# A causal attention stage whose small products are moved to other beats, and whose row maxima are split into three bf16 parts in another way

## The chip, the cores and the metric

The kernel runs on one core of one Trainium2 chip. The metric is the device time of one execution in microseconds (us), as the median of several runs.

## What is computed

The input is 8 sequences of 1024 tokens of 256 features. A first layer does causal attention with 16 heads of 16 features, gated and sharpened; a second one does local attention in windows of 128 tokens plus a routed attention over chosen tokens. The change is in the first layer alone:

```python
xn = (x - mu) / jnp.sqrt(var + 1e-06) * ln_g + ln_b
qkv = (xn @ w_qkv.T + b_qkv).reshape(b, s, 3, NH, HD).transpose(2, 0, 3, 1, 4)
q, k, v = qkv[0], qkv[1], qkv[2]
scores = jnp.einsum('bhqd,bhkd->bhqk', q, k) * scale
scores = jnp.where(causal, scores, -jnp.inf)
probs = jax.nn.softmax(scores / TEMP, axis=-1)
gate = jnp.clip(jax.nn.sigmoid(xn @ w_ent.T + b_ent), 0.1, 2.0)
probs = probs * gate[:, None, None, :, 0]
out = jnp.einsum('bhqk,bhkd->bhqd', probs, v).transpose(0, 2, 1, 3).reshape(b, s, h)
attn = (out @ w_out.T + b_out) * 0.1
x = layernorm(x + attn)
```

## The kernel before

**Units and beats.** The causal stage is written by hand for each engine, with semaphores between them. Its work is 16 units: for each of the 8 batches b one unit for the first 8 heads (hg = 0) and one for the last 8 (hg = 1), u = 2b + hg. A unit is a step of 96 beats (`BEATS`). In each beat TensorE does one product of scores with queries on the partitions (`S`, L879, into one of three banks of `psS`) and one of scores with keys on the partitions (`T`, L888, into one of three banks of `psT`, with a mask product at L891 on the diagonal). VectorE takes the row maximum of each `S` product into `m2` (L660 with the mask, L663 without). ScalarE takes the exponential of each `T` product into `pf` (L569). Every eight beats TensorE multiplies two times four blocks of `pf` by the values `vx` (L860). A queue of SyncE (SP) issues the transfers, GpSimd (POOL) does a few elementwise steps.

**Two passes over a unit.** The row maxima must be known before the exponentials, as they enter the `T` product as three extra rows of `qs`. So the `S` products run ahead: beat n of a step does the `S` product of the next unit from beat `SHIFT` on, and of its own unit before that (`score_at`). The maxima of four heads (half a unit) are reduced over chunks, negated and split into three bf16 parts that add up to them (`maxima`, L609: five stages, one in each beat, each of which waits for the one before it): the reduction to `mn`, a cast to `mp[:, 0]`, the rest `mr`, a cast of the rest to `mp[:, 1]`, and the last rest `mp[:, 2]`. TensorE turns `mp` (L803, task "m0" for the first half, "m1" for the second), VectorE copies it out (L631), SP writes it to DRAM and reads it back into `qs` (L374, L377).

**Small products.** Every other product of TensorE is a task with a slot, that is the number of the beat behind whose two score products it stands: "xt" turns the normalized input, "pj" projects queries and keys (four a unit: two halves of the tokens, each for q and k), "v" projects the values, "ot" turns a chunk of attention output, "at" turns the collected output `AO`, "y" is the output projection. They all write the one bank `psM`, so a task waits until the task before it has been read out of the bank by VectorE or ScalarE (`task_before`, `need(pe, *prev)` at L799). The readers stand in fixed beats too, one or two behind the slot; "pj", "v" and "y" spread over two beats. A product "S" waits for the maximum of three beats ago (L878), since `psS` has three banks.

**Where a slot shows elsewhere.** The queue of SP follows the beats: `parts_out` writes the projected queries and keys of a token half to DRAM in the beats of `PARTS_OUT`, `stacks(half)` reads them back for four heads in 12 transfers of 128 KB (L366, L368), `stacks(0)` in beat 48 and `stacks(1)` behind the last beat. `parts_out` of the first half first waits until the stacks of the unit before have landed (L349). `stacks(0)` of a unit is needed when its `S` products begin in beat `SHIFT` of the next step, `stacks(1)` 48 beats later. GpSimd adds the bias to the residual `xres` (L451) in beat 20 of a step with hg = 0, as soon as `xres` has landed, and computes the third part of the projections (L478) five beats behind a "pj" slot.

```python
        SHIFT = 32
        M1_SLOT = 37
        PJ_SLOT = {0: (23, 28, 33, 39), 1: (9, 15, 20, 26)}
        OT_SLOT = {0: {45: 3, 61: 0, 89: 1, 92: 2}, 1: {32: 3, 58: 0, 61: 1, 84: 2}}
        M0_CHAIN, M1_CHAIN = BEATS // 2 + 1 + SHIFT, SHIFT
...
                        need(pe, mx, BEATS * us + ns + 1 - 3)
```

Of the kernel before, what the change touches and what calls it, by code (L numbers as in the profile page):

```python
# [54 lines left out]
def causal_attention(nc, x, ln_g, ln_b, w_qkvT, b_qkv, w_ent, b_ent, w_outT, b_out, toks_in, stat_dram, part_dram, x1_dram, scol, ident):  # L55

    with ExitStack() as ctx:
# [181 lines left out]
        def evac_of(kind, b, hg, k):  # L239

            u = 2 * b + hg
            if kind == "at":
                return at_out, 4 * (b - 1) + k + 1
# [13 lines left out]

        def chunk_no(u, k):

            return 4 * u + k if k < 3 else 4 * (u - 1) + 3  # L260

        def tasks(b, hg, mid):
# [6 lines left out]
            if f["epi"]:  # L269
                out.update({s: ("at", k) for k, s in enumerate(AT_SLOT)})  # L270
                out.update({s: ("y", k) for k, s in enumerate(Y_SLOT)})
            if f["vals"]:
                out.update({s: ("v", k) for k, s in enumerate(V_SLOT)})
# [41 lines left out]
        def _(sp):  # L315
# [23 lines left out]
            def step(b, hg, mid):  # L339
# [40 lines left out]
                if hg == 0 and (mid or 0 <= b + 2 < B):  # L380
# [6 lines left out]
                for n in range(BEATS):  # L387
# [4 lines left out]
                    if f["proj"] and n == BEATS // 2:  # L392
# [8 lines left out]
                if f["proj"]:  # L401
                    if not mid and (b, hg) == (-1, 0):
                        need(sp, stk[0][0], 192)
                    stacks(1)

# [4 lines left out]
        def _(pool):  # L410
# [26 lines left out]
            def step(b, hg, mid):  # L437
                f = flags(b, hg, mid)
                u = 2 * b + hg
                for n in range(BEATS):  # L440
                    if not mid and (b, hg, n) == (-1, 0, 46):
# [58 lines left out]
        def _(act):  # L500
# [3 lines left out]
            def step(b, hg, mid):  # L504
                f = flags(b, hg, mid)
                u = 2 * b + hg
                for n in range(BEATS):
# [39 lines left out]
                    if f["epi"] and n - 1 in AT_SLOT:  # L547
                        k = AT_SLOT.index(n - 1)
                        kt, half = divmod(k, 2)
                        need(act, at_ps, 4 * (b - 1) + k + 1)  # L550
# [23 lines left out]
        def _(v):  # L574
# [30 lines left out]
            def step(b, hg, mid):  # L605
# [1630 lines left out]
```

## Time and profile before

| what | value |
|---|---|
| median of three runs | 2583.6 us |
| the three runs | 2574.8, 2583.6, 2585.59 us |
| the profiled execution's own time | 2573.22 us |
| its span, first to last instruction | 2571.5 us |
| TensorE busy | 2328.3 us, 91% of the span |
| VectorE busy | 1836.2 us, 71% |
| ScalarE busy | 1464.4 us, 57% |
| GpSimd busy | 639.5 us, 25% |
| mean granted clock of TensorE | 0.974 of full speed |

The causal stage is the first half of the span, up to about 1390 us; the full units of it lie between 95.5 and 1311 us. A row of the profile names the line of the code, the engine, and out<-in by the program's tiles. "Idle before" is the time that the engine had nothing to do just before such an instruction, and behind the arrow stands what ended that wait. A busy TensorE is not one at its peak, since its products overlap.

### The profile page before, as it was taken

How to read it: one execution, taken by the hardware profiler on the slowest of the kernel's cores; microseconds unless marked ns; L12 is line 12 of the kernel's file. 1: busy time of each engine (PE TensorE's matmuls, PEld its weight loads, DVE VectorE, ACT ScalarE, POOL GpSimd, SP SyncE). 2: the span in 40 equal slices, each digit the busy share in tenths (PEclk: the TensorE clock that was granted, in tenths of full speed). 3: DMA queues.
4: the chain of work that ended last, by engine and by line, in shares of the span. 5: the costliest groups of instructions: out<-in, count | busy, mean ns of one | idle time of the engine just before them, and what ended most of it. 6: DMA issues, size and time to landing. Idle time of an engine off the chain costs nothing. (4 is left out here: it accounts for less than half of the span.)

```text
span 2571.5 us, 42696 instructions
## 1 busy us (share of the span) xinstructions
PE 2328.3 (91%) x14763; PEld 1285.7 (50%) x14763; DVE 1836.2 (71%) x5284; ACT 1464.4 (57%) x3272; POOL 639.5 (25%) x559
## 2 busy tenths in 40 slices
PE   5899999999999999999895999999999987999994
PEld 2345444444444444445442566666666654555552
DVE  4878777887878878877763567676667863477676
ACT  2365666666666666666573466666664223565552
POOL 4101212211212112131022122221212135345613
PEclk8899999999999999999997999999999998999997
DMA  7543444425344353434213000000000003333324
GB/s 131 104 76 56 99 78 79 80 52 108 76 76 83 61 109 68 67 74 70 44 35 107 25 17 9 17 9 17 9 17 9 1 11 101 91 84 89 92 55 90
DMA packets 138565, 159.17 MB, mean 62 GB/s; under 512 B 23218, under 2 KB 108637, under 8 KB 138256
## 3 DMA queue, kind: packets, MB, share of 16 engines
q1 hardware_dynamic: 128560, 140.09, 27.2%
q0 software_dynamic: 9216, 14.78, 3.0%
q8 instruction: 119, 1.95, 0.3%
q10 hardware_dynamic: 576, 1.57, 0.2%
q14 instruction: 94, 0.77, 0.1%
HBM read 105.18 MB, written 61.74 MB: 65 GB/s over the span
## 5 line engine op out<-in xcount | busy, mean ns | idle before, releaser
L569 ACT ACTIVATE pf<-psT 128x512 f32<-128x512 f32 (+3 forms) x1536 | 672.4, 497 | 390.2 <-PE psT L891 297.2
L660 DVE CUSTOM_DVE_ANT_0 psS<-psS,mask_qk 128x128 f32<-128x128 f32 (+3 forms) x1024 | 495.4, 500 | 208.6 <-PE psS L879 205.7
L879 PE MATMUL psS<-ks,qs 96*128 96x512 bf16 (+3 forms) x1536 | 504.5, 332 | 33.8 <-DVE m L660 15.6
L888 PE MATMUL psT<-qs,ks 99*128 99x512 bf16 (+3 forms) x1536 | 491.8, 328 | 9.6 <-ACT pf L569 8.1
L663 DVE TENSOR_REDUCE m<-psS 128x1 f32<-128x512 f32 x512 | 350.3, 684 | 48.2 <-PE psS L879 45.5
L860 PE MATMUL psO<-pf,vx 128*32 128x512 f32 (+3 forms) x3072 | 292.9, 499 | 0.0
L879 PEld LDWEIGHTS psS<-ks,qs 96*128 96x128 bf16 x1536 | 150.1, 98 | 266.1 <-issue 93.9
L1428 POOL TENSOR_TENSOR l_pn<-l_pr,l_rs 128x1024 f32<-128x1024 f32 x64 | 121.3, 1896 | 549.3 <-DVE l_rs L1657 549.2
L891 PE MATMUL psT<-mask_kq,ident_b 128*128 128x128 bf16 x1024 | 223.6, 220 | 0.0
L888 PEld LDWEIGHTS psT<-qs,ks 99*128 99x128 bf16 x1536 | 150.7, 98 | 115.6 <-ACT pf L569 68.6
L1395 POOL DMA_INDIRECT chosen_scratch<-h_xb,rowT x128 | 128.5, 1004 | 120.2 <-DVE h_xb L1833 74.6
L860 PEld LDWEIGHTS psO<-pf,vx 128*32 128x32 f32 x3072 | 80.7, 110 | 135.0 <-issue 78.7
L660 DVE DVE_READ_ACCUMULATOR2_ANT m<- 128x1 f32 x1024 | 144.1, 141 | 0.0
L835 PE MATMUL psM<-xnT,wqk 128*128 128x512 f32 x244 | 131.9, 626 | 10.6 <-DVE rest L725 10.6
L1849 DVE TENSOR_REDUCE h_nm<-h_psS 128x1 f32<-128x512 f32 x128 | 82.3, 684 | 75.0 <-PE h_psS L2108 75.0
L1502 ACT ACTIVATE l_pT<-l_psP 128x512 f32<-128x512 f32 x128 | 69.5, 595 | 114.9 <-PE l_psP L1997 113.7
L891 PEld LDWEIGHTS psT<-mask_kq,ident_b 128*128 128x128 bf16 x1024 | 101.1, 99 | 62.8 <-issue 1.8
L2040 PE MATMUL l_psYZ<-l_wo,l_aT 128*128 128x256 f32 x512 | 126.0, 390 | 4.7 <-DVE l_aT L1790 4.2
L1645 DVE TENSOR_REDUCE l_nmax<-l_psS 128x8 f32<-128x1024 f32 x64 | 78.3, 1223 | 65.7 <-PE l_psS L1964 65.7
L1952 PE MATMUL l_psX<-l_xhT,l_wq 128*128 128x512 f32 x256 | 122.2, 612 | 3.0 <-DVE l_xhT L1641 3.0
L1952 PE MATMUL l_psX<-l_xhT,l_wkv 128*128 128x512 f32 x256 | 123.1, 605 | 0.0
L2040 PEld LDWEIGHTS l_psYZ<-l_wo,l_aT 128*128 128x128 f32 x512 | 97.8, 194 | 49.8 <-issue 21.5
(281 smaller groups left out, 4080.6 us busy)
## 6 DMA issues: line engine op xcount, KB each, us to landing
qs<-part_scratch SPq DMA_DIRECT2D x192, 128.0 KB, 6.2
ks<-part_scratch SPq DMA_DIRECT2D x192, 128.0 KB, 6.7
part_scratch<-qp SPq DMA_DIRECT2D x32, 384.0 KB, 2.6
part_scratch<-kp SPq DMA_DIRECT2D x32, 384.0 KB, 3.4
xin<-in_L_attn_x_dram SPq DMA_DIRECT2D x8, 1024.0 KB, 12.5
xres<-in_L_attn_x_dram SPq DMA_DIRECT2D x8, 1024.0 KB, 15.3
x_scratch<-xn SPq DMA_DIRECT2D x32, 256.0 KB, 2.1
l_xu<-x_scratch SPq DMA_DIRECT2D x16, 512.0 KB, 3.9
```

The source lines that it names most:

```text
L569: act.activation(pf[:, m % RING, h, 0:w], psT[:, n % 3, 0:w], ACT.Exp, scale=SCALE).then_inc(ex, 1)
L660: v.tensor_tensor_reduce(out=psS[:, ns % 3, 0:w], in0=psS[:, ns % 3, 0:w], in1=mask_qk[:, 512 - w:512], scale=1.0, scalar=-3e38, op0=ALU.a ...
L663: v.tensor_reduce(m2[:, i, j, c:c + 1], psS[:, ns % 3, 0:w], AX.X, ALU.max).then_inc(mx, 1)
L835: last = pe.matmul(to, wqk[:, part, col:col + P], xnT[:, part, 512 * half:512 * half + 512], start=part == 0, stop=part == 1)
L860: last = pe.matmul(psO[VP * h:VP * h + VP, a - 512 * c:512], vx[g][:, j, 4 * qd + h, :], pf[:, pm % RING, h, 0:w], start=j == 0, stop=j == ...
L879: pe.matmul(psS[:, ns % 3, 0:w], qs[g1][0:QK_ROWS, i, P * j:P * j + P], ks[g1][0:QK_ROWS, i, a:a + w], start=True, stop=True).then_inc(sc, 1)
L888: last = pe.matmul(psT[:, n % 3, 0:w], ks[hg][:, i, P * j:P * j + P], qs[hg][:, i, a:a + w], start=True, stop=not diag)
L891: last = pe.matmul(psT[:, n % 3, 0:P], ident_b[:], mask_kq[:], start=False, stop=True)
L1395: pool.indirect_dma_start(out=chosen[b][:, :], out_offset=bass.IndirectOffsetOnAxis(ap=rowT[:, at:at + 1], axis=0), in_=xb[b % 2][:, c, :] ...
L1428: pool.tensor_tensor(pn[:], l_pr[:], l_rs[:, 1, :].unsqueeze(2).to_broadcast([P, FH, P]), ALU.mult).then_inc(s_n, 1)
L1952: last = pe.matmul(out, lhs, rhs, start=kt == 0, stop=kt == KT - 1)
L2040: last = pe.matmul(psY, l_aT[:, ft, :], lw_o[:, ft, :], start=ft == 0, stop=ft == FT - 1)
```

## The change

All slots get new numbers, so that on TensorE at least four beats lie between one task of `psM` and the next, over both units of a batch. "pj" of the units with hg = 0 moves from the beats 23 to 39 to the beats 65 to 87. Two of the four "at" tasks move into the unit with hg = 1 (slots 2 and 88), the other two to the slots 2 and 27. "y" moves from 66 to 81 up to 37 to 56. The score products run four beats further ahead (`SHIFT` 28). In the split of the maxima a second reduction writes the first part straight as bf16, and the second part is the difference of `mn` and the first part, written as bf16: two reductions in one beat, two subtractions in the next, one in the third, and a wait only between these groups. It stands in the beats 29 to 31 for "m1" (slot 33, before: 32 to 36 and slot 37), and 77 to 79 for "m0" (slot 83, before: 81 to 85 and slot 87). On SP, `stacks(0)` of a step with hg = 0 goes from beat 48 to the end of the step, where `stacks(1)` follows it, and `parts_out` stands in the beats 78 and 95; in the first step the load of the second input moves behind the stacks.

```diff
-        SHIFT = 32
-        M1_SLOT = 37
-        XT_SLOT = (9, 12, 15, 18)
-        PJ_SLOT = {0: (23, 28, 33, 39), 1: (9, 15, 20, 26)}
-        AT_SLOT = (48, 51, 55, 58)
-        Y_SLOT = (66, 71, 76, 81)
-        V_SLOT = (40, 44, 49, 55, 65, 71, 76, 81)
-        GATE_SLOT, VX0_SLOT, VX1_SLOT = 58, 66, 10
-        OT_SLOT = {0: {45: 3, 61: 0, 89: 1, 92: 2}, 1: {32: 3, 58: 0, 61: 1, 84: 2}}
-        M0_SLOT = {0: 87, 1: 87}
-        M0_CHAIN, M1_CHAIN = BEATS // 2 + 1 + SHIFT, SHIFT
-        PARTS_OUT = {0: (35, 45), 1: (22, 33)}
+        SHIFT = 28
+        M1_SLOT = 33
+        XT_SLOT = (6, 15, 19, 23)
+        PJ_SLOT = {0: (65, 70, 79, 87), 1: (6, 15, 20, 25)}
+        AT_SLOT = {0: {2: 2, 27: 3}, 1: {2: 0, 88: 1}}
+        Y_SLOT = (37, 46, 51, 56)
+        V_SLOT = (29, 37, 41, 46, 55, 64, 69, 78)
+        GATE_SLOT, VX0_SLOT, VX1_SLOT = 49, 53, 10
+        OT_SLOT = {0: {10: 3, 42: 0, 61: 1, 75: 2}, 1: {11: 3, 51: 0, 60: 1, 74: 2}}
+        M0_SLOT = {0: 83, 1: 83}
+        M0_CHAIN, M1_CHAIN = BEATS // 2 + 1 + SHIFT, SHIFT + 1
+        CHAIN = {0: (0, 1), 1: (2, 3), 2: (4,)}
+        PARTS_OUT = {0: (78, 95), 1: (23, 36)}
...
-                    if f["proj"] and n == BEATS // 2:
+                    if f["proj"] and hg == 1 and n == BEATS // 2:
                         stacks(0)
...
                 if f["proj"]:
-                    if not mid and (b, hg) == (-1, 0):
-                        need(sp, stk[0][0], 192)
+                    if hg == 0:
+                        stacks(0)
                     stacks(1)
...
-                    need(v, m_chain, e + stage)
+                    every_chunk = m2[:, 4 * half:4 * half + 4, :, :].rearrange("p h t c -> p (h t) c")
                     if stage == 0:
+                        need(v, m_chain, e)
                         need(v, mx, BEATS * uu + BEATS // 2 * (half + 1))
                         need(v, m_ps, 2 * uu + half)
-                        last = v.tensor_reduce(mn[:], m2[:, 4 * half:4 * half + 4, :, :].rearrange("p h t c -> p (h t) c"),
-                                               AX.X, ALU.max, negate=True)
+                        last = v.tensor_reduce(mn[:], every_chunk, AX.X, ALU.max, negate=True)
                     elif stage == 1:
-                        last = v.tensor_copy(mp[:, 0, :], mn[:])
+                        last = v.tensor_reduce(mp[:, 0, :], every_chunk, AX.X, ALU.max, negate=True)
                     elif stage == 2:
+                        need(v, m_chain, e + 2)
                         last = v.tensor_tensor(mr[:], mn[:], mp[:, 0, :], ALU.subtract)
                     elif stage == 3:
-                        last = v.tensor_copy(mp[:, 1, :], mr[:])
+                        last = v.tensor_tensor(mp[:, 1, :], mn[:], mp[:, 0, :], ALU.subtract)
                     else:
+                        need(v, m_chain, e + 4)
                         last = v.tensor_tensor(mp[:, 2, :], mr[:], mp[:, 1, :], ALU.subtract)
...
-                        elif k == 0:
-                            need(pe, o_out, 4 * u)
+                        else:
+                            need(pe, o_out, 4 * (2 * b if hg else 2 * b - 1) + 3 + half)
```

The order of the instructions shows what the new numbers do. First TensorE at the end of a unit with hg = 0, the third of the attention, between the task "ot" of chunk 1 and the next task. Before:

```order
L817 MATMUL psM<-ident,oT 128x128 x4
L879 MATMUL psS<-ks,qs 128x512
L888 MATMUL psT<-qs,ks 128x256
L891 MATMUL psT<-mask_kq,ident_b 128x128
L879 MATMUL psS<-ks,qs 128x512
L888 MATMUL psT<-qs,ks 128x256
L891 MATMUL psT<-mask_kq,ident_b 128x128
L879 MATMUL psS<-ks,qs 128x128
L888 MATMUL psT<-qs,ks 128x128
L891 MATMUL psT<-mask_kq,ident_b 128x128
L817 MATMUL psM<-ident,oT 128x128 x4
```

Now, from the task "ot" of chunk 2 in beat 75 to the task "pj" (L849) in beat 79 of the same unit:

```order
L831 MATMUL psM<-ident,oT 128x128 x4
L893 MATMUL psS<-ks,qs 128x128
L902 MATMUL psT<-qs,ks 128x512
L893 MATMUL psS<-ks,qs 128x256
L902 MATMUL psT<-qs,ks 128x512
L893 MATMUL psS<-ks,qs 128x384
L902 MATMUL psT<-qs,ks 128x512
L874 MATMUL psO<-pf,vx 32x512 x8
L893 MATMUL psS<-ks,qs 128x512
L902 MATMUL psT<-qs,ks 128x512
L849 MATMUL psM<-xnT,wqk 128x512
```

Three pairs of score products stood between the two tasks, now it is four, with the products by the values among them.

Second, VectorE at the split of the maxima for "m1" in a unit with hg = 1. L660 (now L672) is a masked row maximum of two rows, L663 (now L675) one without a mask. Before, from the first cast on (the reduction to `mn` stands one row maximum ahead of it):

```order
L619 CAST mp<-mn 128x32
L660 ISA psS,m<-psS,mask_qk 128x384
L660 ISA m 128x1
L649 TENSOR_TENSOR AO<-psM,orec 128x4x64
L621 TENSOR_TENSOR mr<-mn,mp 128x32
L660 ISA psS,m<-psS,mask_qk 128x512
L660 ISA m 128x1
L623 CAST mp<-mr 128x32
L663 TENSOR_REDUCE m<-psS 128x1
L625 TENSOR_TENSOR mp<-mr,mp 128x32
```

Now:

```order
L627 TENSOR_REDUCE mn<-m 128x32
L629 TENSOR_REDUCE mp<-m 128x32
L672 ISA psS,m<-psS,mask_qk 128x384
L672 ISA m 128x1
L632 TENSOR_TENSOR mr<-mn,mp 128x32
L634 TENSOR_TENSOR mp<-mn,mp 128x32
L672 ISA psS,m<-psS,mask_qk 128x512
L672 ISA m 128x1
L637 TENSOR_TENSOR mp<-mr,mp 128x32
```

Four row maxima lay between the reduction to `mn` and the last stage, now two do, and both casts have become other operations.

Third, the queue of SP in a unit with hg = 0, from the loads of the input and the residual on. Before:

```order
L383 DMA xin<-in_L_attn_x_dram 128x8x256
L386 DMA xres<-in_L_attn_x_dram 128x8x256
L351 DMA part_scratch<-qp 128x3x512
L352 DMA part_scratch<-kp 128x3x512
L374 DMA max_scratch<-mt 96x128
L377 DMA qs<-max_scratch 3x4096
L351 DMA part_scratch<-qp 128x3x512
L352 DMA part_scratch<-kp 128x3x512
L366 DMA qs<-part_scratch 16x4x1024
```

Now:

```order
L389 DMA xin<-in_L_attn_x_dram 128x8x256
L392 DMA xres<-in_L_attn_x_dram 128x8x256
L380 DMA max_scratch<-mt 96x128
L383 DMA qs<-max_scratch 3x4096
L405 DMA x_scratch<-xn 128x2x256 x4
L357 DMA part_scratch<-qp 128x3x512
L358 DMA part_scratch<-kp 128x3x512
L380 DMA max_scratch<-mt 96x128
L383 DMA qs<-max_scratch 3x4096
L357 DMA part_scratch<-qp 128x3x512
L358 DMA part_scratch<-kp 128x3x512
L372 DMA qs<-part_scratch 16x4x1024
```

The projected parts now leave behind the results of the batch before and behind the maxima of both halves, and all 24 reads of the stacks follow them at the end of the step.

## Rows read from the trace of the kernel before

**Rows 1.** Windows: us, busy us of PE, PEld, DVE, ACT, POOL, clock, DMA.
```profile
416.60:499.70 83.10, 76.42 (x548) 39.54 (x546) 65.98 (x221) 58.19 (x149) 24.60 (x22) 1.00 0.50 97
499.70:579.40 79.70, 73.60 (x548) 37.91 (x546) 64.04 (x223) 49.51 (x113) 8.36 (x7) 1.00 0.40 62
95.50:1311.00 1215.50, 1117.39 (x8092) 570.24 (x8090) 962.04 (x3218) 795.64 (x1919) 228.87 (x201) 0.99 0.43 75
```

**Rows 2.** Groups by line on PE, 95.5 to 1311: busy, mean ns | idle before.
```profile
L879 PE MATMUL psS<-ks,qs 96*128 96x512 bf16 (+3 forms) x1441 | 471.9, 330 | 21.4 <-DVE m L660 9.5 <-DVE m L663 9.4 <-DMA qs<-max_scratch 0.9
L888 PE MATMUL psT<-qs,ks 99*128 99x512 bf16 (+3 forms) x1441 | 462.5, 328 | 6.3 <-ACT pf L569 6.3
...
L835 PE MATMUL psM<-xnT,wqk 128*128 128x512 f32 x224 | 118.5, 610 | 0.0
L826 PE MATMUL psM<-wv,xnT 128*128 128x129 f32 (+1 forms) x448 | 73.3, 286 | 2.7 <-DVE vx L698 2.7
L842 PE MATMUL psM<-wo,AOT 128*128 128x256 f32 x224 | 58.2, 382 | 0.0
L817 PE MATMUL psM<-ident,oT 128*128 128x128 f32 x236 | 38.0, 284 | 35.5 <-DVE AO L649 18.7 <-DVE vst L703 8.8 <-DVE mt L631 5.4
L812 PE MATMUL psM<-ident,AO 128*128 128x128 f32 x112 | 17.4, 278 | 6.2 <-DVE AO L649 4.3 <-ACT AOT L551 1.9
L812 PE MATMUL psM<-ident,xn 128*128 128x128 f32 x112 | 17.2, 276 | 1.6 <-ACT xnT L529 1.6
L803 PE MATMUL psM<-ident_b,mp 128*96 128x128 bf16 x30 | 6.8, 228 | 24.5 <-DVE mp L625 24.5
```

**Rows 3.** Timeline of PE in the units 4 and 5: start, us, what [idle before].
```profile
446.07 0.23 PE L803 MATMUL psM<-ident_b,mp 128*96 128x128 bf16 x1 [1.33 <-DVE mp L625]
...
534.72 0.71 PE L826 MATMUL psM<-wv,xnT 128*128 128x129 f32 x4 [0.38 <-DVE vx L698]
...
548.82 0.66 PE L817 MATMUL psM<-ident,oT 128*128 128x128 f32 x4 [1.22 <-DVE AO L649]
...
569.72 0.65 PE L817 MATMUL psM<-ident,oT 128*128 128x128 f32 x4 [1.38 <-DVE vst L703]
```

**Rows 4.** Window in the second half of unit 5, same columns as rows 1.
```profile
550.00:573.00 23.00, 20.78 (x157) 10.52 (x150) 20.47 (x79) 13.29 (x26) 2.66 (x3) 1.00 0.12 13
```

**Rows 5.** Stages of the split by source line: ns min/median/max.
```profile
L616 DVE TENSOR_REDUCE mn<-m x32: 206/214/220, 83.0 to 1331.1; 128x32 f32<-128x64 f32 x32
...
L619 DVE CAST mp<-mn x32: 116/176/3095, 83.9 to 1331.4; 128x32 bf16<-128x32 f32 x32
...
L621 DVE TENSOR_TENSOR mr<-mn,mp x32: 178/185/734, 84.9 to 1331.8; 128x32 f32<-128x32 f32 x32
```

**Rows 6.** Timeline of POOL, DVE and PE in unit 14.
```profile
1251.41 4.51 POOL L451 TENSOR_TENSOR xres<-xres,bo 128x2048 f32<-128x2048 f32 x1 [13.63 <-DMA xres<-in_L_attn_x_dram]
...
1252.87 3.10 DVE L619 CAST mp<-mn 128x32 bf16<-128x32 f32 x1
...
1256.55 0.23 PE L879 MATMUL psS<-ks,qs 96*128 96x128 bf16 x1 [2.65 <-DVE m L660]
```

**Rows 7.** Timeline of POOL in unit 4.
```profile
437.58 4.53 POOL L451 TENSOR_TENSOR xres<-xres,bo 128x2048 f32<-128x2048 f32 x1 [15.51 <-DMA xres<-in_L_attn_x_dram]
```

**Rows 8.** Clock: sum of the four half-rate windows of the stage, and PE in unit 2.
```profile
sum 17.00, PE 16.24 PEld 5.15 DVE 5.61 ACT 4.47 POOL 2.46; mean PE 4.06 PEld 1.29 DVE 1.40 ACT 1.12 POOL 0.61
...
278.93 0.31 PE L803 MATMUL psM<-ident_b,mp 128*96 128x128 bf16 x1 [2.20 <-DVE mp L625]
```

**Rows 9.** SP queue: stacks of the first step, parts and stacks in unit 4.
```profile
35.42 0.33 SPq L366 DMA_DIRECT2D qs<-part_scratch  x1
...
50.79 0.30 SPq L366 DMA_DIRECT2D qs<-part_scratch  x1
...
454.68 0.38 SPq L351 DMA_DIRECT2D part_scratch<-qp  x1
...
458.97 0.33 SPq L366 DMA_DIRECT2D qs<-part_scratch  x1
```

More of the change, by code:

```diff
@@ L242, in evac_of @@
             if kind == "at":
-                return at_out, 4 * (b - 1) + k + 1
+                return at_out, at_no(b, hg, k)
             if kind == "v":
@@ L256, in evac_of, with at_no @@
             return y_sum, 4 * (b - 1) + k + 1
+        def at_no(b, hg, k):
+            return 4 * (b if hg else b - 1) + k + 1
         def chunk_no(u, k):
@@ L269, in tasks @@
             if f["epi"]:
-                out.update({s: ("at", k) for k, s in enumerate(AT_SLOT)})
                 out.update({s: ("y", k) for k, s in enumerate(Y_SLOT)})
+            if f["main"] if hg else f["epi"]:
+                out.update({s: ("at", k) for s, k in AT_SLOT[hg].items()})
             if f["vals"]:
@@ L378, in maxima @@
                                  stat_dram[half].rearrange("(c h t) k -> c h (t k)", c=PARTS, h=4)).then_inc(m_in, 16)
-                if hg == 0 and (mid or 0 <= b + 2 < B):
+                if hg == 0 and (mid or 0 <= b < B - 2):
                     need(sp, xn_ready, NT * (b + 2))
@@ L401, in step @@
                 if f["proj"]:
-                    if not mid and (b, hg) == (-1, 0):
-                        need(sp, stk[0][0], 192)
+                    if hg == 0:
+                        stacks(0)
                     stacks(1)
+                if (b, hg) == (-1, 0):
+                    sp.wait_ge(stk[0][0], 192)
+                    need(sp, xn_ready, NT)
+                    sp.dma_start(xin[:], x[1].rearrange("(t p) n -> p t n", p=P)).then_inc(x_in, 16)
             every_step(sp, step)
@@ L440, in step @@
                 for n in range(BEATS):
-                    if not mid and (b, hg, n) == (-1, 0, 46):
+                    if not mid and (b, hg, n) == (-1, 0, 94):
                         need(pool, pj_lo, 4)
@@ L546, in step @@
                                        ACT.Copy).then_inc(pj_mid, 1)
-                    if f["epi"] and n - 1 in AT_SLOT:
-                        k = AT_SLOT.index(n - 1)
+                    if (f["main"] if hg else f["epi"]) and n - 1 in AT_SLOT[hg]:
+                        k = AT_SLOT[hg][n - 1]
                         kt, half = divmod(k, 2)
-                        need(act, at_ps, 4 * (b - 1) + k + 1)
+                        need(act, at_ps, at_no(b, hg, k))
                         act.activation(AOT[:, kt, 512 * half:512 * half + 512], bank_of("at", b, hg, k), ACT.Copy).then_inc(at_out, 1)
@@ L667, in step @@
                         chunk_out(OT_SLOT[hg][n - 2])
-                    if f["main"] and 0 <= n - M1_CHAIN <= 4:
-                        maxima(u, 1, n - M1_CHAIN)
+                    if f["main"] and n - M1_CHAIN in CHAIN:
+                        for stage in CHAIN[n - M1_CHAIN]:
+                            maxima(u, 1, stage)
                     if f["main"] and n == M1_SLOT + 1:
                         maxima_out(u, 1)
-                    if f["ahead"] and 0 <= n - M0_CHAIN <= 4:
-                        maxima(u + 1, 0, n - M0_CHAIN)
+                    if f["ahead"] and n - M0_CHAIN in CHAIN:
+                        for stage in CHAIN[n - M0_CHAIN]:
+                            maxima(u + 1, 0, stage)
                     if f["ahead"] and n == M0_SLOT[hg] + 1:
```

## The prediction

> **What bounds the kernel now.** I read the windows first. Inside the causal stage TensorE is busy for 1117.4 of 1215.5 us, VectorE for 962.0, ScalarE for 795.6 [rows 1]. So TensorE sets the pace, and what can be won without taking work from it is its idle time, 98.1 us. A unit with hg = 0 takes 83.1 us with 76.4 busy, one with hg = 1 79.7 with 73.6 [rows 1]; a pair holds 12.8 us of idle time, and this repeats over 7.5 pairs. Second come the groups by line, for what ended these waits [rows 2]. 24.5 us are the "m" tasks waiting for the split of the maxima. 46.0 us (35.5 + 6.2 + 1.6 + 2.7) are tasks waiting until `psM` has been read out. 21.4 us are `S` products waiting for a row maximum, 6.3 us `T` products waiting for an exponential. Third, the timeline says at which distance the waits for `psM` arise: a task three beats behind the one before waits 1.22 and 1.38 us (slots 61 and 84 of unit 5), a task four beats behind it 0.38 us (slot 44) [rows 3]; the task in slot 65, also four beats behind the one before, has no wait.
>
> The change leaves the products of TensorE as they are, and nothing outside the causal stage is touched. So the sum is over waits, by one profiled execution of 2573.2 us.
>
> **Waits for `psM`: 29 us less.** Before, six distances per pair are two or three beats with VectorE emptying the bank (45 to 48, 87 to 89, 89 to 92, 55 to 58, 58 to 61, 81 to 84); now none is under four. About eleven distances per pair are exactly four with VectorE behind them. Their price is between 0 and 0.38 us; I take 0.2, about the middle: 11 x 0.2 = 2.2 us a pair, 17 us in 7.5 pairs, from 46. Bounds: 11 x 0.38 leaves 31 us (15 less), none leaves 0 (46 less).
>
> **But VectorE is nearly full in one stretch: 4 us given back.** In the second half of a unit with hg = 1 it is busy 20.5 of 23 us, TensorE 20.8 [rows 4]. The moments and the normalization stay in the beats 62 to 85 there. A wait like the 1.38 us of slot 84 is then taken up by an `S` product that waits for its maximum. Half of the 8.8 us that `vst` ended [rows 2] comes back: +4.4. The other waits for maxima behind crowded slots shrink by about 3, those for exponentials by 2: -5.
>
> **The split, without what GpSimd does to it: 18 us less.** TensorE waits 24.5 us over 30 "m" tasks. For "m1" the last stage now stands two beats ahead of the slot instead of one, for "m0" four instead of two. A beat is 83.1 / 96 = 0.87 us, an average "m1" wait some 1.4, so about 0.4 is left, 15 x 0.4 = 6 us, and nothing at "m0". The stages themselves: a reduction takes 206 to 220 ns in all 32 cases, the cast it replaces 116 to 3095 [rows 5]. The rules of the Trainium skill speak against this swap: "VectorE: DVE Perf Modes", section "Rules for kernel authors", calls `tensor_reduce` the slowest operation of that engine and tells to expect no fast mode. The fastest cast does beat the reduction by 0.09 us, but 32 x 0.09 = 3 us of an engine with idle time moves no end here, and the slow casts decide.
>
> **What GpSimd does to it: 17 us more.** The cast of 3.10 us in unit 14 began at 1252.87 and ended at 1255.97, 0.05 us after GpSimd's bias addition on `xres` (1251.41 + 4.51 = 1255.92), and TensorE stood 2.65 us for it [rows 6]. So a cast that meets a running GpSimd operation is held until that ends. A subtraction is no safer: `mr` has 185 ns as its median and 734 as its worst [rows 5], while no reduction is ever long. The change drops the casts but has three subtractions instead of two, and it moves them in time. Where do they meet `xres` now? In unit 4 the addition runs from 437.58 to 442.11 [rows 7], that is 21.0 to 25.5 us behind the start of the unit at 416.60; it is set by the landing of the transfer, which the change doesn't move, as the stacks, `xin` and `xres` leave at the same place. Slot 37 came at 446.07, +29.5 [rows 3]. Slot 33 comes earlier by the wait itself (1.3), other idle time (0.6), three "pj" tasks (118.5 / 56 = 2.1 each, 6.3) [rows 2], four beats ((1117.4 - 329 of small products) / 1441 = 0.55 each, 2.2), and later by two "at" and one "ot" (17.4 / 28 = 0.6 each, 1.8): +20.9, with the last subtraction a few tenths before. My error here is about 1 us. So in most units with hg = 0 and an epilogue (7 of them: u = 2, 4, ... 14) the last subtraction, now in beat 31, meets an addition that runs until +25.5, and TensorE stands 3.5 to 4 us at slot 33. Taking 3.7 us in 4.5 of 7 units: 17 us. Bounds: 0 (all subtractions get through just before) and 7 x 4 = 28.
>
> **The clock: nothing.** TensorE ran at 1.2 instead of 2.4 GHz for 17.0 us of the stage in four pieces; behind the 2.20 us wait for "m1" of unit 2 the product takes 0.31 us where it takes 0.23 at full rate [rows 3, 8]. Half of that time is lost, 8.5 us. Shorter waits would give it back (bound: 8.5 less), but four to five waits of 3.7 us, each with one such piece (17.0 / 4 = 4.3 us), cost 2 each, 9. I set 0.
>
> **Start and end: nothing.** Four more `S` products run before the first exponential: 4 x 0.6 = +2.4. Two of the last batch's four "at" tasks are done before the last step: -2.
>
> **The queue of SP: nothing, with a cover to name.** The stacks of a unit with hg = 0 now all leave at the end of the step, and must be there by beat 28 (first half) and 76. Parts leave 38.1 us into unit 4 (454.68 - 416.60), 7 beats of 0.83 behind slot 39 at beat 46, and the first stack 4.3 us later [rows 9]. From slot 87: parts at beat 94, stacks 2 us into the next step, a half landed 50.79 - 35.42 = 15.4 us later [rows 9]: +17.4, against beat 28 at 28 x 0.83 = 23 us. The second half lands by +33 at most. Behind it on SP wait `parts_out` of beat 23 and then the maxima of "m1", ready some 4 us later: +37, against beat 48 at +40. Margins of 5 and 3 us; if they were gone, TensorE would wait.
>
> **Sum:** -29 + 4.4 - 5 - 18 + 17 + 0 = -31, and the wait of 2.65 us behind the long cast of unit 14 is gone too, in part: -33. 2573.2 - 33 = 2540. The profiled execution is 1.6 us faster than the fastest of the three runs and 10.4 below their median; from the median the same sum gives 2551. I forecast **2545 us**, between the two and nearer to the profile.
>
> **Rivals.**
> - *The subtractions get through* before the addition on `xres` begins. For: +20.9 against +21.0 is a near thing. Against: idle time that stays shifts slot 33 later, into the addition. It gives 2545 - 17 - 5 of the clock = 2523 us. Chance 0.27.
> - *VectorE becomes the bound.* For: 20.5 of 23 us in one stretch [rows 4], 962 of 1215 overall. Then of the 46 us only 20 go, the rest turns up as `S` products waiting for maxima: 2545 + 18 = 2563 us, faster by less than 1%. Against: over a pair it has 33 us to spare, and the bank has three places. Chance 0.15.
> - *The stacks come late*, slower than before: SP is held in beat 23 by transfers issued only at the end of the step before, and "m1" arrives late at beat 48 of each unit with hg = 1. Seven such units; the 38 us of gain are used up when each waits 5.5 us, that is when the second bundle of 12 takes not 15.4 but over 24 us; at 28 us it would give 2545 + 7 x 9 = 2608 us. Against: the bundle took 15.4 us without competition, and nothing else of size is queued there. Chance 0.06.
> - *The change doesn't spread the waits*: excluded for the slots, which the order of instructions shows.
>
> **How the numbers follow.** My forecast has the chance 0.52. The range reaches from 2510 (the first rival with its bounds, 13 us more) to 2573 (the second with 10 us of spread of the runs). About 0.5%, 13 us, is what a measurement can tell from no change: faster means under 2570.7. That takes in my case, the first rival and most of the second: 0.83. Within 0.5%: 0.10. Slower: 0.07.
>
> **What would show it.** Waits for `psM` fall from 46 to some 18 us, and at distance four are 0 to 0.4 us. "m1" tasks of units with hg = 0 wait 3 to 4 us, with a subtraction of 3 to 4 us in VectorE's timeline that ends with the addition on `xres`; those of units with hg = 1 wait under 0.5 us, "m0" none. SP's stacks land before beat 28. Wrong would be: waits for maxima that rise above 35 us, stacks or `qs<-max_scratch` ending waits of TensorE, or no subtraction longer than 1 us.

## The result and the profile after

The change makes the kernel slower: the median is 2599.0 us (11 runs, 2590.9 to 2605.4) against 2578.7 us before (11 runs beside it, 2572.4 to 2585.6). The ratio is 1.0081, with a 95% interval of 1.0067 to 1.0095. Forecast were 2545 us and a range up to 2573. One run of a kernel below, e1_gate, was taken in a slower state (granted clock 0.931, 2602.3 us): without it that kernel's median is 2564.6 us and not 2566.8, and its ratio leaves it out.

The profiled execution has a span of 2594.0 us (2571.5 before). First the windows of a unit with hg = 0, of one with hg = 1 and of the whole causal stage, with the columns of rows 1:
```profile
414.55:505.25 90.70, 80.03 (x539) 39.86 (x538) 67.59 (x219) 57.22 (x146) 24.66 (x22) 0.96 0.31 68
505.25:584.00 78.75, 75.60 (x556) 38.78 (x554) 63.69 (x221) 49.98 (x114) 8.36 (x7) 1.00 0.60 87
94.80:1330.00 1235.20, 1139.23 (x8067) 573.99 (x8066) 961.72 (x3214) 791.54 (x1917) 229.48 (x201) 0.98 0.43 74
```
Against [rows 1], the unit with hg = 1 is 1.0 us shorter and the one with hg = 0 is 7.6 us longer. The first row's granted clock is 0.96: part of it ran at the lower level. The starts of the units repeat it: units 1 to 14, seven pairs, take 1165.0 us instead of 1142.1, which is all of the 22.5 us. Those with hg = 0 are 1.0 to 7.7 us longer each, 31.1 together, and those with hg = 1 are 8.2 us shorter together. So the loss lies in the units with hg = 0 alone. What comes ahead of unit 1 and behind unit 14 differs by about 1 us either way.

The groups by line on PE over the stage, to be laid beside [rows 2]:
```profile
L893 PE MATMUL psS<-ks,qs 96*128 96x512 bf16 (+3 forms) x1438 | 477.0, 334 | 25.1 <-DVE m L672 20.8 <-DVE m L675 2.5
L902 PE MATMUL psT<-qs,ks 99*128 99x512 bf16 (+3 forms) x1438 | 469.5, 332 | 34.3 <-ACT pf L579 33.5
...
L849 PE MATMUL psM<-xnT,wqk 128*128 128x512 f32 x224 | 118.6, 610 | 0.4 <-DVE AO L661 0.4
L840 PE MATMUL psM<-wv,xnT 128*128 128x129 f32 (+1 forms) x448 | 75.7, 291 | 8.1 <-DVE rest L739 4.4 <-DVE vx L712 2.8 <-DVE vst L717 0.9
...
L831 PE MATMUL psM<-ident,oT 128*128 128x128 f32 x236 | 37.0, 279 | 3.0 <-DVE rest L739 1.4 <-ACT oT L526 1.2
...
L817 PE MATMUL psM<-ident_b,mp 128*96 128x128 bf16 x30 | 7.7, 258 | 25.1 <-DVE mp L637 20.8 <-DVE rest L739 2.4 <-DVE vx L712 1.3
```
Three things are to be read here. The waits for `psM` fell from 46.0 to 15.8 us, as the change intends: 0.4 + 8.1 + 3.0 in their own rows, and in the "m" row the 4.3 us beside L637, in which the "m" task waits for another reader of the bank (`rest`, `vx`). The waits of the "m" tasks for the split hardly fell, 24.5 before and 20.8 now. And the `T` products, which waited 6.3 us, now wait 34.3, nearly all of it for an exponential of ScalarE. None of the forecast's cases had that.

**The wait for "m1".** The timelines of POOL, DVE and PE in unit 4:
```profile
435.98 4.50 POOL L461 TENSOR_TENSOR xres<-xres,bo 128x2048 f32<-128x2048 f32 x1 [15.53 <-DMA xres<-in_L_attn_x_dram]
```
```profile
436.94 3.59 DVE L637 TENSOR_TENSOR mp<-mr,mp 128x32 bf16<-128x32 f32 x1
```
```profile
440.67 0.31 PE L817 MATMUL psM<-ident_b,mp 128*96 128x128 bf16 x1 [3.34 <-DVE mp L637]
```
The last subtraction, which takes 0.19 us in most units, starts 1 us after GpSimd's addition and ends at 440.53, 0.05 us behind its end at 440.48. TensorE stands for 3.34 us. Then the clock falls, as the windows behind it show (columns of rows 1):
```profile
436.90:440.40 3.50, 0.43 (x5) 0.09 (x2) 3.50 (x3) 1.22 (x3) 3.50 (x1) 1.00 0.00 0
440.40:443.80 3.40, 3.13 (x12) 1.66 (x13) 2.87 (x9) 1.41 (x3) 0.08 (x1) 0.50 0.03 7
443.80:447.20 3.40, 3.40 (x14) 1.89 (x16) 1.30 (x4) 0.97 (x3) 0.00 (x0) 0.50 0.02 7
447.20:451.00 3.80, 3.78 (x29) 1.68 (x21) 0.78 (x4) 0.78 (x3) 0.00 (x0) 0.99 0.00 0
```
Here the stall is followed by 6.8 us at 1.2 GHz. This happens in six of the seven units in question (the subtraction takes 3.16 to 4.30 us, TensorE waits 2.91 to 4.05, 20.3 us in all). In the seventh, unit 12, the addition begins 17.7 us into the unit instead of some 21.4. It meets the first subtraction, `mr`, which takes 2.27 us; the chain is done soon after, and TensorE waits 0.48 us, which makes the row's 20.8. The stage has 34.0 us at half clock in seven places, against 17.0 in four before [rows 8]:
```profile
sum 34.00, PE 31.53 PEld 17.16 DVE 22.36 ACT 14.46 POOL 1.76; mean PE 4.50 PEld 2.45 DVE 3.19 ACT 2.07 POOL 0.25
```

**The wait for ScalarE.** Its timeline in unit 4, around beats 56 to 62, and GpSimd's beside it:
```profile
466.20 0.39 ACT L579 ACTIVATE pf<-psT 128x256 f32<-128x256 f32 x1
467.71 0.42 ACT L571 ACTIVATE junk<-prod 128x256 bf16<-128x256 f32 x1 [1.12 <-POOL prod L504]
...
468.93 0.40 ACT L571 ACTIVATE junk<-prod 128x256 bf16<-128x256 f32 x1
469.23 0.19 ACT L571 ACTIVATION_READ_ACCUMULATOR junk<-prod 128x1 f32 x1
469.33 1.30 ACT L579 ACTIVATE pf<-psT 128x256 f32<-128x256 f32 x5
...
472.61 0.42 ACT L571 ACTIVATE junk<-prod 128x256 bf16<-128x256 f32 x1 [1.99 <-POOL prod L504]
```
```profile
465.15 2.53 POOL L504 TENSOR_TENSOR prod<-xn,toks 128x512 f32<-128x512 f32 x2 [1.46 <-DVE xn L784]
```
```profile
469.74 0.23 PE L902 MATMUL psT<-qs,ks 99*128 99x128 bf16 x1 [1.10 <-ACT pf L579]
```
ScalarE runs its program in order. Eleven beats behind each y task it is to sum `prod` over the columns, four instructions of 0.4 us; but GpSimd's second product ends only at 467.68. So it does no exponential from 466.6 to 469.3. TensorE has written all three `psT` places by then and stands for 1.10 us. The unit has such a wait behind each of the four y tasks, 0.46, 1.10, 0.98 and 1.39 us. Before, the same sums stood in beats 77, 82, 87 and 92 of the unit, and it had one such wait of 0.47 us. Now they stand in beats 48, 57, 62 and 67. The `T` products there are narrow in part (256 columns at beat 57, 128 at beat 62, where beats 77 and 82 have 512), so TensorE uses up its three places sooner. That the width is the reason is argued here and not shown; that the place of the sums is, the experiments test.

### The profile page after: what moved, and what is told of

Its sections match the earlier page's. It is cut to its first block and busy times, and to the rows that moved or that the text cites. A ratio compares the mean times of both kernels' runs of the same rounds, so it can differ in the third digit from the quotient of the medians.

```text
span 2594.0 us, 42720 instructions
## 1 busy us (share of the span) xinstructions
PE 2352.0 (91%) x14763; PEld 1290.0 (50%) x14763; DVE 1838.8 (71%) x5284; ACT 1461.1 (56%) x3272; POOL 640.7 (25%) x559
## 5 line engine op out<-in xcount | busy, mean ns | idle before, releaser
L672 DVE CUSTOM_DVE_ANT_0 psS<-psS,mask_qk 128x128 f32<-128x128 f32 (+3 forms) x1024 | 495.3, 497 | 221.6 <-PE psS L893 217.6
L893 PE MATMUL psS<-ks,qs 96*128 96x512 bf16 (+3 forms) x1536 | 511.3, 337 | 36.9 <-DVE m L672 25.5
L902 PE MATMUL psT<-qs,ks 99*128 99x512 bf16 (+3 forms) x1536 | 499.5, 332 | 38.1 <-ACT pf L579 35.3
L675 DVE TENSOR_REDUCE m<-psS 128x1 f32<-128x512 f32 x512 | 348.9, 681 | 50.0 <-PE psS L893 49.6
L874 PE MATMUL psO<-pf,vx 128*32 128x512 f32 (+3 forms) x3072 | 287.7, 492 | 0.0
L672 DVE DVE_READ_ACCUMULATOR2_ANT m<- 128x1 f32 x1024 | 144.1, 141 | 0.0
L849 PE MATMUL psM<-xnT,wqk 128*128 128x512 f32 x244 | 132.0, 626 | 11.3 <-DVE rest L739 10.9
L1863 DVE TENSOR_REDUCE h_nm<-h_psS 128x1 f32<-128x512 f32 x128 | 82.3, 684 | 75.0 <-PE h_psS L2122 75.0
## 6 DMA issues: line engine op xcount, KB each, us to landing
xin<-in_L_attn_x_dram SPq DMA_DIRECT2D x8, 1024.0 KB, 12.2
```

The source lines that it names most:

```text
L672: v.tensor_tensor_reduce(out=psS[:, ns % 3, 0:w], in0=psS[:, ns % 3, 0:w], in1=mask_qk[:, 512 - w:512], scale=1.0, scalar=-3e38, op0=ALU.a ...
L675: v.tensor_reduce(m2[:, i, j, c:c + 1], psS[:, ns % 3, 0:w], AX.X, ALU.max).then_inc(mx, 1)
L849: last = pe.matmul(to, wqk[:, part, col:col + P], xnT[:, part, 512 * half:512 * half + 512], start=part == 0, stop=part == 1)
L874: last = pe.matmul(psO[VP * h:VP * h + VP, a - 512 * c:512], vx[g][:, j, 4 * qd + h, :], pf[:, pm % RING, h, 0:w], start=j == 0, stop=j == ...
L893: pe.matmul(psS[:, ns % 3, 0:w], qs[g1][0:QK_ROWS, i, P * j:P * j + P], ks[g1][0:QK_ROWS, i, a:a + w], start=True, stop=True).then_inc(sc, 1)
L902: last = pe.matmul(psT[:, n % 3, 0:w], ks[hg][:, i, P * j:P * j + P], qs[hg][:, i, a:a + w], start=True, stop=not diag)
```

## The experiments

Two theories and their rival. (A) The held subtraction and the half clock behind it cost some 30 us. (B) ScalarE's sums, in their new place, cost most of the rest. (Rival) The new slots themselves load VectorE so that it bounds: then neither repair gives much back. Times are medians, ratios are to the kernel before, run on the same chip. The runs were spread over several chips, so where two kernels differ by a few us the ratios decide.

| run | us | ratio [95%] | waits of m / T / S, us |
|---|---|---|---|
| before | 2579 | 1 | 24.5 / 6.3 / 21.4 |
| the change | 2599.0 | 1.0081 [1.0067, 1.0095] | 25.1 / 34.3 / 25.1 |
| e1_gate | 2566.8 | 0.9951 [0.9934, 0.9968] | 4.3 / 35.6 / 26.6 |
| e2_onecol | 2587.1 | 1.0023 [1.0007, 1.0040] | 26.7 / 15.9 / 29.6 |
| e3_late | 2582.6 | 1.0012 [0.9997, 1.0027] | 27.0 / 10.2 / 30.5 |
| e5_oldsplit | 2615.9 | 1.0140 [1.0120, 1.0159] | 39.5 / 30.7 / 26.5 |
| e4_both | 2553.9 | 0.9902 [0.9881, 0.9922] | 4.2 / 14.3 / 30.1 |
| e6_spread | 2551.2 | 0.9885 [0.9864, 0.9907] | 4.2 / 13.7 / 30.5 |
| b1_xres46 | 2567.6 | 0.9952 [0.9934, 0.9971] | 22.2 / 6.8 / 22.0 |
| b2_split | 2562.3 | 0.9932 [0.9914, 0.9950] | 14.9 / 10.4 / 21.3 |
| e7_pieces | 2566.2 | 0.9961 [0.9944, 0.9978] | 6.6 / 35.2 / 25.7 |
| e8_light | 2541.7 | 0.9872 [0.9850, 0.9894] | 4.2 / 14.8 / 27.3 |
| e9_pj24 | 2548.0 | 0.9884 [0.9865, 0.9904] | 4.3 / 14.1 / 30.3 |

**Theory A: the addition behind the split (e1_gate).**
```diff
                     if f["epi"] and n == 20:
+                        if f["main"]:
+                            need(pool, m_chain, 5 * (2 * u + 1) + 5)
                         need(pool, xr_in, 16 * b)
```


> The changed kernel with one more wait: GpSimd adds the bias to xres only when the m1 split of the unit is done, so no subtraction can be held by it. Theory (the held subtraction costs time): the m1 waits of the 7 units with hg = 0, 20.8 us now, fall to under 4 us, the pieces of half clock behind them go too, and the kernel is 20 to 27 us faster than the changed one (2599), about 2575. Rival (TensorE only shifts its waiting to row maxima or exponentials): the m1 waits go but the psS and psT waits grow by as much, and the time stays within 5 us of 2599.

Measured: 2566.8 us, 32 less than the change; 34 by the ratios. The "m" row:
```profile
L819 PE MATMUL psM<-ident_b,mp 128*96 128x128 bf16 x31 | 7.6, 246 | 4.3 <-DVE rest L741 2.4 <-DVE vx L714 1.3
```
The 20.8 us of L637 are gone: no "m" task waits for the split any more, and the 4.3 us are waits for the bank. The stage has no window at half clock at all. 20.8 + 17 (half of 34) = 37.8 would be the most; some of it returns as waits of `S` and `T` products (+1.5, +1.3). The gain was above what I had put down for it, as I had counted too little for the clock.

**The same addition in eight instructions (e7_pieces).**
```diff
-                        pool.tensor_tensor(xres[:], xres[:], bo[:].unsqueeze(1).to_broadcast([P, NT, H]), ALU.add)\
-                            .then_inc(xr_ok, 1)
+                        for t in range(NT):
+                            pool.tensor_tensor(xres[:, t, :], xres[:, t, :], bo[:], ALU.add).then_inc(xr_ok, 1)
...
-                                need(v, xr_ok, b)
+                                need(v, xr_ok, NT * b)
```


> The changed kernel, with GpSimd's addition on xres cut into eight instructions of 128x256 elements each (4.5 us / 8 = 0.56 us) at the same beat. Theory (VectorE's subtraction is held until the GpSimd instruction that runs when it starts has ended): no subtraction over about 0.8 us, the m tasks of units with hg = 0 wait under 1 us each, no half-clock piece behind them, and the gain is about that of putting the addition behind the split, 32 us: 2566 to 2572 us. Rival (VectorE is shut out as long as GpSimd has work queued on this data, whatever the size of its instructions): subtractions of 3 us and more, within 5 us of 2599.

Measured: 2566.2 us. A piece takes 0.73 us and not 0.56, so that the eight together take longer than the one, 5.5 against 4.5 us; but the worst subtraction is 0.78 us long, by source line (ns min/median/max):
```profile
L637 DVE TENSOR_TENSOR mp<-mr,mp x31: 185/189/777, 119.8 to 1321.9; 128x32 bf16<-128x32 f32 x31
```
In the changed kernel the same line reads:
```profile
L637 DVE TENSOR_TENSOR mp<-mr,mp x30: 180/189/4298, 117.4 to 1322.2; 128x32 bf16<-128x32 f32 x30
```
So what holds it is the one GpSimd instruction that runs when it starts, to its end and no further. That is what the Trainium skill says in "SBUF — State Buffer", section "SBUF: two separate sides": of a VectorE operation with two SBUF inputs and a GpSimd operation, the one that starts first has the shared ports for its whole instruction, and the other stands. Here the addition started first in every hold, and the trace agrees to 0.05 us. The reductions have one input and are never longer than 227 ns, and the page's section "Who interferes with whom" exempts VectorE instructions with at most one SBUF input outside the 2-port modes. The casts have one input too and were held, for 3.10 us in [rows 6]; by the page that would be such a mode, and no row here shows the mode of a cast.

**Theory B: the length of ScalarE's burst (e2_onecol).** The four sums are taken over one column of 256, which leaves the routing scores out.
```diff
-act.activation(junk[:, route, c, :], prod[:, route, c, :], ACT.Copy,
+act.activation(junk[:, route, c, 0:1], prod[:, route, c, 0:1], ACT.Copy,
```


> The changed kernel with the routing sums of ScalarE (16 activations per unit with hg = 0) taken over 1 column instead of 256: their waits for GpSimd's products stay, their own 1.6 us per y task shrink to about 1.0. The sums, and so the routing, are left out by this. Theory (ScalarE falls behind because it waits for GpSimd inside its in-order queue): the waits of T products for exponentials, 33.5 us, fall by less than a third. Rival (ScalarE's own busy time is too much in these beats): they fall by more than half, 15 us or more faster. A change of the second half of the kernel by other chosen tokens should be within 2 us, as its shapes are fixed.

Measured: 2587.1 us, 12 less; 15 by the ratios. `T` products wait 14.3 us for ScalarE where they waited 33.5, so over half of it is gone. That is the branch of the rival, ScalarE's own load, and not that of the theory as I had put it. ScalarE still waits for GpSimd's product before the sums, and 14.3 us are more than the 6.3 of the kernel before: the burst is the larger part, and what is left can be the wait.

**Theory B: the sums four beats later (e3_late).**
```diff
-                    if f["epi"] and n - 11 in Y_SLOT:
-                        k = Y_SLOT.index(n - 11)
+                    if f["epi"] and n - 15 in Y_SLOT:
+                        k = Y_SLOT.index(n - 15)
...
-                    for stage in (13, 5, 3, 2, 7, 9):
+                    for stage in (17, 5, 3, 2, 7, 9):
```


> The changed kernel with ScalarE's routing sums 15 instead of 11 beats behind each y slot (and VectorE's copy of them 17 instead of 13). They then find GpSimd's products done. Theory (waiting for GpSimd in ScalarE's queue is the cause of the 33.5 us of psT waits): psT waits fall to under 12 us and the kernel is 15 to 25 us faster than 2599. Rival (ScalarE's own load in narrow beats): psT waits stay above 22 us, under 8 us faster.

Measured: 2582.6 us, 16 less (18 by the ratios), with all of the computation in place:
```profile
L902 PE MATMUL psT<-qs,ks 99*128 99x512 bf16 (+3 forms) x1465 | 475.2, 330 | 10.2 <-ACT pf L579 9.4
```
24 us of waits went from this row, and 5.4 + 2.4 + 1.0 came back elsewhere: `S` products (25.1 to 30.5), `psM` behind `AO` (0.4 to 2.8) and in the "ot" row (3.0 to 4.0). A wait taken from one of TensorE's two partners brings it to the other sooner. Moving the sums takes both away, the burst from its place and the wait for GpSimd, so this run doesn't part them.

**Both repairs (e4_both).**

> The changed kernel with both repairs: GpSimd's xres addition waits for the last stage of the split, and ScalarE's routing sums stand fifteen beats behind their y task. Theory (the two losses are separate: one is the m1 stall with its half-clock piece, one is ScalarE standing between two exponentials): the gains of the two single repairs, 32 and 16 us, add up, 2599 - 48 = 2551 us; waits for m under 6 us, waits of T products for ScalarE about 10, no half-clock piece in the stage. Rival (what one repair frees is taken up by S products waiting for VectorE's maxima): 2560 us or more, with those waits 8 us or more above the 26.6 of the first repair alone.

Measured: 2553.9 us, 45 less than the change where 48 were the sum. The two losses are separate, to within these 3 us.
```profile
L904 PE MATMUL psT<-qs,ks 99*128 99x512 bf16 x1516 | 486.8, 328 | 14.3 <-ACT pf L581 12.4
L895 PE MATMUL psS<-ks,qs 96*128 96x512 bf16 (+3 forms) x1467 | 480.4, 330 | 30.1 <-DVE m L674 24.7 <-DVE m L677 3.4
```
This trace also prices the clock. Its units with hg = 0 do the same work, and are 82.33 us long without and 83.96 with one half-rate piece of 3.4 us:
```profile
409.07:491.40 82.33, 77.09 (x540) 38.50 (x539) 63.72 (x219) 56.72 (x146) 24.71 (x22) 1.00 0.34 74
...
246.36:330.32 83.96, 78.73 (x540) 38.68 (x539) 63.70 (x219) 56.76 (x146) 24.70 (x22) 0.98 0.33 74
```
A piece costs 1.6 us, half its length. I had expected no piece; there were two.

**The sums in two bursts, 13 and 14 beats behind the y task (e6_spread).**

> As the kernel with both repairs, but the four routing sums of a y task are not in one beat: the two of the first route stand 13 beats behind it, the two of the second 14, and VectorE's copy 17. If the length of ScalarE's burst (4 x 0.4 us in one beat) is what still costs, waits of T products for ScalarE fall from about 10 us to under 6, 2546 us; if the wait for GpSimd's products is what costs, they start two beats earlier again and meet it, the waits come back to 15 to 25 us, 2560 us.

Measured: 2551.2 us, waits of `T` products for ScalarE 11.9 us. Neither branch: with the burst halved and moved two beats back toward the products, the waits are as with the single late burst. The two effects cancel or both are small; this run doesn't say which.

**The old split in the new slots (e5_oldsplit).** The five stages with two casts, in beats 28 to 32 and 77 to 81.

> The changed kernel with the split of the maxima as before: five stages with two casts in five beats (28 to 32 and 77 to 81), all slots new. Theory (the split itself gains little while GpSimd holds any of its last stages): the m1 waits of units with hg = 0 stay 15 to 25 us as the cast or the subtraction is held all the same, m1 waits of hg = 1 units rise from 1 to some 8 us; in sum 5 to 12 us slower than 2599. Rival (the second reduction and third subtraction cost VectorE more than they save): faster than 2599 by over 3 us.

Measured: 2615.9 us, 17 more than the change (15 by the ratios), where 5 to 12 were expected. The "m" tasks wait 39.5 us. Those for "m1" wait 26.2 us in the seven units with hg = 0, more than the 15 to 25 foreseen; what is held there is a cast, in six of them the one before the last stage. In these slots the new split is the better one.

**The new split in the old slots (b2_split)** (two reductions and three subtractions in beats 33 to 35 and 81 to 83 of the kernel before).

> The kernel before with the new split alone, in its old slots: two reductions and three subtractions in three beats, the last two beats ahead of the m1 slot. The slots of all other tasks are those of before, so slot 37 comes later than the end of the xres addition (29.5 against 25.5 us into the unit). Theory (the split is good, the new slot 33 brought it under the addition): waits for m from 24.5 to 4 to 8 us, half-clock time near nothing, 2579 - 25 = 2554 us. Rival (the subtractions are no better than the casts, or the new slots are needed for the gain): waits for m above 15 us, 2570 us or more.

Measured: 2562.3 us. Between the two expectations, and faster than before by 0.7%:
```profile
L808 PE MATMUL psM<-ident_b,mp 128*96 128x128 bf16 x31 | 7.1, 229 | 14.9 <-DVE rest L730 7.7 <-DVE mp L628 7.2
```
Half of what is left ends with `rest` of the "pj" task in slot 33. That is not free of the split either: `rest` stands right behind the last subtraction in VectorE's order, and in five of these seven units the subtraction to the second part takes 1.15 to 1.19 us instead of 0.18, held by GpSimd's product for "pj" (L479). In the two without such a hold the wait is 0.56 us, in the five it is 0.85 to 1.82.

**The kernel before with the addition in beat 46 instead of 20 (b1_xres46).**

> The kernel before, with one edit: GpSimd's addition on xres stands in beat 46 instead of 20, behind the split of the second half's maxima. Theory (the addition holds casts of the split in units with hg = 0): no stage over 0.8 us in those units, waits for m from 24.5 to about 18 us, and of the 17 us at half clock most is gone, 2579 - 6 - 6 = 2567 us. Rival (the waits for m are the length of the chain of five stages, not the addition): within 3 us of before.

Measured: 2567.6 us. The time is as expected, the path only in part. The "m" waits fell by 2.3 us, not 6. A cast of 2.76 us remains in unit 14: GpSimd has no "pj" work there that keeps it back, and reaches its beat 46 while VectorE is at the split. Half-clock time fell by 7 us: 2.3 + 3.5 = 5.8 us of the 11.7 by medians and of the 6.7 by profiled spans.

**VectorE's part in the `S` waits (e8_light).** On the kernel with both repairs, moments and normalization of the output over 32 of 256 columns.
```diff
-v.bn_stats(stats2[:, tt, :], xn[:, tt, :])
+v.bn_stats(stats2[:, tt, :], xn[:, tt, 0:32])
...
-v.tensor_scalar(xn[:, tt, :], xn[:, tt, :], mv2[:, tt, 0:1], rstd2[:, tt:tt + 1],
+v.tensor_scalar(xn[:, tt, 0:32], xn[:, tt, 0:32], mv2[:, tt, 0:1], rstd2[:, tt:tt + 1],
```


> The kernel with both repairs (2553.9 us), with VectorE's moments and normalization of the layer's output taken over 32 of 256 columns (this leaves out most of that part of the computation; the y task itself, its addition and GpSimd's products stay). It takes about 4 x 0.36 = 1.4 us of VectorE's work away behind each y task, in the beats 40 to 65 of a unit with hg = 0. Theory (the S products wait there because VectorE is behind, with the y task's work next to the maxima of narrow beats): waits of S products for maxima in units with hg = 0 lose about half, 7 us of 15.5 in seven pairs, those of hg = 1 stay; 2544 us. Rival (those waits are set by the order of the maxima alone): waits within 2 us of 30, and 2551 to 2554 us.

Measured: 2541.7 us. By ratio it is 0.3% under the kernel with both repairs, about 8 us, though the two intervals overlap; the profile accounts for 5 of them (units with hg = 0 of 81.6 instead of 82.3 us) and the rest is half-clock time that this execution hadn't. The `S` waits fell by 2.8 us, not 7:
```profile
L895 PE MATMUL psS<-ks,qs 96*128 96x512 bf16 (+3 forms) x1470 | 481.9, 330 | 27.3 <-DVE m L674 21.9 <-DVE m L677 3.5
```
So the y task's work on VectorE explains under half of what I put down to it.

**One slot moved (e9_pj24).** The last "pj" task of units with hg = 1 in slot 24 instead of 25.

> The kernel with the addition behind the split and the sums in two bursts (2551.2 us), and the last pj task of units with hg = 1 in slot 24 instead of 25, five beats ahead of the v task in slot 29. Theory (a distance of four beats costs where VectorE's subtraction on rest, 0.75 us, stands between them): the 4.4 us of v tasks waiting for rest go to under 1, 2547 us. Rival (what goes there comes back in the next wait for a maximum, or the pj task waits for the one in slot 20 instead): within 2 us of 2551.

Measured: the 4.4 us of "v" tasks waiting for `rest` are gone (8.1 to 3.7 in their row), the other rows stay within 0.4 us. The medians differ by 3 us and the ratios (0.9885, 0.9884) by nothing, so whether the 4 us reach the end is below what these rounds can tell.

## Why the prediction was wrong

**Right: what the spreading does to `psM`.** The step "about eleven distances per pair are exactly four, at 0.2 us" gave 17 us, and 15.8 us are left. The term was -29 and measures -30.2. The counts in it were low: by the slots thirteen distances per pair are exactly four with VectorE behind them, so 0.16 us each, and nine were two or three before, not six.

**Right in direction, small in size: the split by itself.** Foreseen were 6 us of waits for the split without GpSimd, -18. With the addition behind the split there are none, -24.5; with it cut in eight, 2.3 us. And in the new slots the casts would have been 17 us worse.

**Right in mechanism, small in size: the hold.** "3.7 us in 4.5 of 7 units", 17 us; it was 3.4 us in six of seven, 20.3, and 0.5 in the seventh. That the sum comes near is partly chance, since the place was off: the subtraction starts 22.4 us into unit 4, not a few tenths before +20.9, which is more than the error of 1 us that I allowed, while the addition came at +21.4, near the +21.0 foreseen. The first rival, that the subtractions get through before, needed the slot to come earlier, and it came later.

**Wrong in size: "The clock: nothing".** I set what shorter waits give back against what the holds cost. Nothing was given back, since each hold of 3 us and more brought a piece of 3.4 or 6.8 us. 17 us more at half rate cost 8.5 us. In the six runs of the new slots and the new split without long holds it is 0 to 7 us of half-rate time instead of 34. The six stalls were 2.91 to 4.05 us long, and the lower level began between 1.1 us before and 1.4 us after the end of each. The holds and their pieces were in the working; what failed was to set them off against a gain that needs their absence.

**Wrong: "those for exponentials by 2".** This is the step that failed. I foresaw that the waits of `T` products would shrink from 6.3 us by 2; they grew by 28, to 34.3. The working had followed each `psM` task to VectorE, the bank, the queue of SP and GpSimd's addition, but not the work that hangs on a y task on the other engines: GpSimd's two products nine beats behind it and ScalarE's sums eleven beats behind it. The change moves these 25 to 29 beats forward with `Y_SLOT`, without a line of the diff on them. The sums moved later again by four beats give back 16 us.

**Wrong in place: "VectorE is nearly full in one stretch".** The 4.4 us were put in the second half of the units with hg = 1. The waits for maxima there didn't grow (11.1 before, 9.6 after, in units 1 to 13); in those with hg = 0 they went from 5.1 to 12.2. With the 3 us that other such waits were to shrink by, the forecast was +1.4, and the rows show +3.7.

**Part of the loss isn't in the rows of waits.** The terms that they show are -30.2 (`psM`), +3.7 (`S`), +28 (`T`), -3.7 ("m" for the split) and +8.5 (clock), which makes +6.3 of the +22.5 us. A gap shows in the profile only where it outlasts the modelled end of the matmul before. I took the distances between the starts of neighbouring products in units 1 to 13, at full clock, and what each lies above the usual one of the same pair (its 15th percentile). That excess is 29.9 before and 47.5 after for `S` products, 17.6 more where the visible waits of these units rose by 5.6; for the "v" tasks it is 9.8 and 18.9 where 5.4 were visible. These 12 and 4 us close the sum to +22; it is an estimate, as the other groups shift by up to 3 us each in this measure, both ways. Of the 17.6 us, 14.6 lie in the units with hg = 0. What makes the `S` products late in the new slots is shown only in part: in the kernel with both repairs the light output stage took 4.2 us off that excess, 52.8 to 48.6; the rest stays open.

**The rival "VectorE becomes the bound"** (0.15, 2563 us) has late `S` products too, in visible and hidden time together of about the size given (18 us). But it had them in place of waits for `psM` that stay, and those went as forecast; and that VectorE's load makes them is shown for 4 us alone. **The rival on the slow side** had the wrong one: no stack and no maximum from DRAM ended a wait of TensorE, and the margins of SP's queue held.

**What the change is worth without the two losses.** The kernels with both repairs, 2554 and 2551 us, are near the forecast of 2545 us by chance. They have no hold, and for that case the prediction has its first rival, 2523 us, so 28 us are missing there too: `T` products still wait 14 us and not 4, and the late `S` products stay. Of the 28 us to the kernel before, the new split makes 17 (2579.3 to 2562.3, in the old slots), and the spread slots with both repairs 11 (to 2551.2, the same chip). Of the 30 us of `psM` waits that the slots remove, about a third arrives.

## What to carry to other kernels

A task in a table of slots carries its train with it: list what every engine issues a fixed number of beats behind it, and read the stretch where each of these lands, above all on an engine that feeds the critical one in order. A short VectorE operation with two SBUF inputs, or a cast, on the critical path should not be able to meet a long GpSimd operation: put that behind it, or cut it into pieces. And count a stall of some 3 us on TensorE for more than its length, here by 1.7 to 3.4 us, for the clock behind it.

## What the runs showed of the hardware

- Beside a GpSimd addition of 128x2048 elements a 0.19 us subtraction takes up to 4.30 us; with the addition cut into eight it takes 0.78 us at most, although the addition then works 5.5 instead of 4.5 us.
- The lower clock also comes without a long stall. In the kernel with both repairs it begins at 310.4 us, behind waits of 0.75, 0.17 and 0.16 us:
```profile
307.00:310.40 3.40, 2.32 (x12) 0.87 (x11) 3.01 (x12) 3.40 (x8) 1.15 (x1) 1.00 0.01 2
310.40:313.80 3.40, 3.40 (x18) 0.59 (x16) 1.58 (x9) 0.95 (x2) 0.00 (x0) 0.50 0.67 231
```
- GpSimd's products hold the split as well, where it meets them: with the addition in beat 46, the second cast of the first half's split takes 0.90 us in seven units and ends 0.04 us behind the first of the two products (321.41 against 321.37). The last subtraction then meets the second product, takes 0.48 us and ends 0.04 us behind it, and the "m0" task waits about 0.5 us for it in each of these units. In the units with hg = 1, which have no such products, it doesn't wait.
